# Attention over graph edges: the kept sums of a tile are added in PSUM by TensorE and copied back by ScalarE; expansion first, turned one-hots two quads ahead

**Profile.** One profiled execution on the slowest core, in us unless ns is written; L12 is line 12 of the kernel. 1 busy time (PEld: TensorE's weight loads), 2 busy tenths in 40 slices (PEclk: granted clock), 3 DMA queues, 4 the chain that ended last, 5 costly groups with the idle time before them and its releaser, 6 DMA issues. The chain is left out here.

```text
span 2934.0 us, 48698 instructions
## 1 busy us (share of the span) xinstructions
PE 2171.8 (74%) x10310; PEld 1657.0 (56%) x10311; DVE 1867.3 (64%) x4563; ACT 911.4 (31%) x2132; POOL 1538.8 (52%) x1278
## 2 busy tenths in 40 slices
PE   3577777778777378999995857777777775559990
PEld 2465555556555256777783545555555553459990
DVE  5566767777777553333617668888888875464446
ACT  0112222222221041222322056666666641103232
POOL 0387888888888202777330066666666630015550
PEclk7676778887787587999996979999999996569995
DMA  6666777777777712222126366666666641712225
GB/s 246 149 94 104 119 124 121 123 118 115 132 118 102 182 46 56 55 69 55 56 68 211 112 203 198 190 191 191 196 194 194 191 114 50 274 47 71 70 68 182
DMA packets 257751, 381.34 MB, mean 130 GB/s; under 512 B 36182, under 2 KB 186117, under 8 KB 257413
## 3 DMA queue, kind: packets, MB, share of 16 engines
q0 software_dynamic: 109808, 194.70, 33.1%
q1 hardware_dynamic: 127957, 155.22, 17.3%
q10 hardware_dynamic: 19904, 30.41, 2.9%
HBM read 264.28 MB, written 115.94 MB: 130 GB/s over the span
## 5 line engine op out<-in xcount | busy, mean ns | idle before, releaser
L1148 POOL DMA_INDIRECT sum_tab<-Vs,spot x416 | 704.4, 1693 | 179.0 <-issue 100.8
L2553 POOL DMA_INDIRECT KV<-kv_tab,iS x448 | 460.8, 1029 | 218.7 <-issue 96.0
L1054 PE MATMUL psV<-XN,Bs 128*128 x832 | 314.5, 486 | 161.1 <-issue 135.6
L1054 PEld LDWEIGHTS psV<-XN,Bs 128*128 128x128 f32 x832 | 155.6, 226 | 292.9 <-issue 286.2
L2744 PE MATMUL psO<-msg,hot 128*128 128x264 f32 x896 | 239.4, 413 | 79.6 <-DVE agg L2663 46.8
L2732 PE MATMUL psQ<-Qs,hotT 128*128 x904 | 240.2, 412 | 55.3 <-issue 37.2
L1123 ACT COPY Vs<-psV 128x512 f32<-128x512 f32 x208 | 121.7, 585 | 462.7 <-DMA sum_tab<-Vs,spot 374.6
L2744 PEld LDWEIGHTS psO<-msg,hot 128*128 128x128 f32 x896 | 173.0, 202 | 132.6 <-issue 104.9
L2732 PEld LDWEIGHTS psQ<-Qs,hotT 128*128 128x128 f32 x904 | 169.6, 200 | 108.5 <-issue 81.4
L1535 POOL DMA_INDIRECT ST<-h_tab,src x192 | 183.8, 958 | 58.5 <-issue 58.5
L2286 POOL DMA_INDIRECT xb<-xn_tab,token_of x64 | 62.4, 975 | 250.4 <-POOLq L148 226.5
(11 more groups left out here) (590 smaller groups left out, 4304.4 us busy)
## 6 DMA issues: line engine op xcount, KB each, us to landing
kb<-key_rows SPq DMA_DIRECT2D x104, 256.0 KB, 4.2
lowB<-low_tab SPq DMA_DIRECT2D x30, 512.0 KB, 5.2
sum_tab<-zeros ACTq DMA_DIRECT2D x52, 256.0 KB, 3.0
parts<-sum_tab SPq DMA_DIRECT2D x20, 640.0 KB, 9.6
ye_tab<-Ye SPq DMA_DIRECT2D x20, 640.0 KB, 3.5
Y<-ye_tab SPq DMA_DIRECT2D x20, 640.0 KB, 9.2
lowB<-sort_tab SPq DMA_DIRECT2D x23, 384.0 KB, 6.6
keyB<-sort_tab SPq DMA_DIRECT2D x22, 384.0 KB, 6.1
```

The costliest lines, as they stand in the source:

```text
L1054: ins = nc.tensor.matmul(psV[:, r % 2, x, :], Bs[:, q % 2, 2 * h + x, :], XN[:, bass.ds(t, 1), :].rearrange("p a d -> p (a d)"), start=Tru ...
L1148: pool.indirect_dma_start(out=sum_tabs[k], out_offset=bass.IndirectOffsetOnAxis(ap=spot[:, s, u:u + 1], axis=0), in_=Vs[:, j % VR, :], in_ ...
L2553: pool.indirect_dma_start(out=KV[:, s, u, :], out_offset=None, in_=kv_tab, in_offset=bass.IndirectOffsetOnAxis(ap=iS[:, s, u:u + 1], axis= ...
```

**Old kernel.**

| what | us |
|---|---|
| median of three runs | 2943.14 |
| the profiled execution, its time | 2935.74 |
| its span in the trace | 2934.0 |
| attention stretch (1706 to 2400 us of the span) | 694 |
| in it, TensorE matmuls busy | 518.6 |
| in it, TensorE weight loads busy (they overlap matmuls) | 377.6 |
| in it, VectorE busy | 574.0 |
| in it, ScalarE busy | 431.4 |
| in it, GpSimd busy | 462.3 |
| ScalarE copy of 128x512 fp32 out of PSUM (another stage), one | 0.585 |
| granted TensorE clock in the attention, share of full speed | 0.95 |

**Computes.**

```python
def _L1_gnn_ref(h, src, dst, W_qkv, b_qkv, W_out, b_out):
    ...
    qkv = (h @ W_qkv + b_qkv).reshape(n, 3, H, DH)
    q, k, v = (qkv[:, 0], qkv[:, 1], qkv[:, 2])
    score = jnp.einsum('ehd,ehd->eh', q[dst], k[src]) * SCALE
    mx = jax.ops.segment_max(score, dst, num_segments=n)
    ex = jnp.exp(score - mx[dst])
    denom = jax.ops.segment_sum(ex, dst, num_segments=n)
    attn = ex / denom[dst]
    msg = attn[:, :, None] * v[src]
    h_new = jax.ops.segment_sum(msg, dst, num_segments=n)
    h_out = jnp.transpose(h_new, (0, 2, 1)).reshape(n, DIM)
    return (h_out + h) @ W_out + b_out
```

**Modification.**

`add` moves from VectorE to ScalarE and becomes a copy: TensorE closes each pair's accumulation with a third matmul, the identity times the tile's row of `acc`, and ScalarE copies `psO` over that row. VectorE keeps only the once-a-group rescale of a tile (`regroup`), now after `scores`. In TensorE's step the order was output, ends, exponents, expansion, columns; it is now expansion, exponents, output, ends, columns. ScalarE makes the transposed one-hot two quads ahead and the other one quad ahead, and comes to its copies last in a step. GpSimd no longer waits for `added`, and its wait for `q_read` moves from the second gather of a quad to the third.

```diff
@@ -2546,10 +2546,8 @@
                                     if zero(b) and k >= 3:
                                         pool.wait_ge(q_read, k - 2)
                                     for u in range(QU * j, QU * j + QU):
-                                        if not zero(b) and u % QU == 1:
+                                        if not zero(b) and u % QU == 2:
                                             hold(pool, q_read, q - 1)
-                                        if not zero(b) and u % QU == 2:
-                                            hold(pool, added, 2 * (q - LAG - 3) + 1)
...
+                                t = dve.value_load(tile_u[0:1, bass.ds(2 * n, 1)], min_val=0, max_val=NT - 1)
                                 tile = acc[:, bass.ds(t, 1), :].rearrange("p a (h c) -> p (a h) c", h=H)
                                 v.tensor_tensor(tile, tile, facS[:, :].unsqueeze(2).broadcast_to([P, H, C1]), ALU.mult).then_inc(rescaled, 1)
-
-                        def add(b, k, x, t):
-
-                            n = 2 * (RING * b + k - LAG - 1) + x
-                            hold(dve, outs, n + 1)
-                            if later(n, 1):
-                                hold(dve, added, n)
-                            if x == 0 and (k - LAG - 1) % HP == 0:
-                                hold(dve, rescaled, 2 * b + (k - LAG - 1) // HP + 1)
-                            v.tensor_tensor(row(acc, t), row(acc, t), psO[:, x, 0:AW], ALU.add).then_inc(added, 1)
 
...
                         def weigh(b, k):
                             slot = (k - LAG) % RING
                             s, u = slot // HP, slot % HP * QU
+                            q = RING * b + k - LAG
                             hold(dve, exd, 2 * b + (k - LAG) // HP + 1)
+                            if later(q, 2):
+                                hold(dve, outs, 2 * (q - 1))
                             v.tensor_tensor(msg[:, k % 2, :, :, 0:DH], KV[:, s, u:u + QU, D:2 * D].rearrange("p x (h c) -> p x h c", c=DH),
...
@@ -2675,31 +2663,23 @@
                             j, past = k % HP, began(b, k - HP) and (new or k < HP)
                             summing = began(b, k - LAG - 1)
                             weighing = began(b, k - LAG) and (new or k < LAG)
-                            if summing:
-                                t = tiles_of(b, k)
                             if past and j == 1:
                                 maxima(b, k)
                             if new:
                                 products(b, k)
                             if past and j == 0:
                                 unit_ends(b, k)
-                            if summing and (k - LAG - 1) % HP == 0:
-                                regroup(b, k, t[0])
                             if new:
                                 scores(b, k)
+                            if summing and (k - LAG - 1) % HP == 0:
+                                regroup(b, k)
                             if past and j == 0:
                                 across(b, k, ["rows"])
-                            if summing:
-                                add(b, k, 0, t[0])
                             if past and j == 0:
                                 across(b, k, ["scans"])
-                                if summing:
-                                    add(b, k, 1, t[1])
                                 across(b, k, ["turns"])
                             if weighing:
                                 weigh(b, k)
-                            if summing and not (past and j == 0):
-                                add(b, k, 1, t[1])
 
                         def body(b):
                             c.at(b, PER)
@@ -2738,13 +2718,19 @@
                             hold(pe, hots, q + 1)
                             hold(pe, weighed, q + 1)
                             hold(pe, dens, q + 1)
-                            for x in range(QU):
-                                if x % 2 == 0 and later(q, 1):
-                                    hold(pe, added, 2 * (q - 1) + x // 2 + 1)
-                                ins = nc.tensor.matmul(psO[:, x // 2, 0:AW], hot[:, QU * slot + x, :], msg[:, (k - 1) % 2, x, :, :].rearrange("p h c -> p (h c)"),
-                                                       start=(x % 2 == 0), stop=(x % 2 == 1))
-                                if x % 2:
-                                    ins.then_inc(outs, 1)
+                            for x in range(2):
+                                n = 2 * q + x
+                                t = pe.value_load(tile_u[0:1, bass.ds(2 * n, 1)], min_val=0, max_val=NT - 1)
+                                if later(q, 1):
+                                    hold(pe, added, n - 1)
+                                for u in range(2):
+                                    nc.tensor.matmul(psO[:, x, 0:AW], hot[:, QU * slot + 2 * x + u, :], msg[:, (k - 1) % 2, 2 * x + u, :, :].rearrange("p h c -> p (h c)"),
+                                                     start=(u == 0), stop=False)
+                                if x == 0 and (k - LAG - 1) % HP == 0:
+                                    hold(pe, rescaled, 2 * b + (k - LAG - 1) // HP + 1)
+                                if later(n, 1):
+                                    hold(pe, added, n)
+                                nc.tensor.matmul(psO[:, x, 0:AW], ident[:, :], row(acc, t), start=False, stop=True).then_inc(outs, 1)
 
                         def step(b, k, new=True):
                             j, past = k % HP, began(b, k - HP) and (new or k < HP)
@@ -2754,19 +2740,19 @@
                                 if later(g, 2):
                                     hold(pe, exd, g - 1)
                                 nc.tensor.transpose(psM[:, 0:P], S[:, o, :, :].rearrange("p i h -> p (i h)"), ident[:, :]).then_inc(rows_s, 1)
+                            if new:
+                                expand(b, k)
+                            if past and j == 1:
+                                hold(pe, exps, g)
+                                nc.tensor.matmul(psM[:, 3 * P + 4:3 * P + 4 + H], star[:, 1, :], ident[0:H, 0:H], start=True, stop=False)
+                                nc.tensor.matmul(psM[:, 3 * P + 4:3 * P + 4 + H], star[:, 0, :], diag[:, :], start=False, stop=True)
+                                nc.tensor.transpose(psM[:, P:2 * P], E[:, :], ident[:, :]).then_inc(backs, 1)
                             if began(b, k - LAG - 1):
                                 out(b, k)
                             if past and j == 0:
                                 hold(pe, ends, 2 * g)
                                 nc.tensor.matmul(psM[0:1, P:2 * P], F[:, P - 1:P], ident[:, :], start=True, stop=True)
                                 nc.tensor.matmul(psM[0:1, 2 * P:3 * P], R[:, 0:1], ident[:, :], start=True, stop=True).then_inc(rowed, 1)
-                            if past and j == 1:
-                                hold(pe, exps, g)
-                                nc.tensor.matmul(psM[:, 3 * P + 4:3 * P + 4 + H], star[:, 1, :], ident[0:H, 0:H], start=True, stop=False)
-                                nc.tensor.matmul(psM[:, 3 * P + 4:3 * P + 4 + H], star[:, 0, :], diag[:, :], start=False, stop=True)
-                                nc.tensor.transpose(psM[:, P:2 * P], E[:, :], ident[:, :]).then_inc(backs, 1)
-                            if new:
-                                expand(b, k)
                             if past and j == 0:
                                 hold(pe, carried, 2 * g)
                                 for n in range(2):
...
@@ -2784,26 +2770,37 @@
 
                     @block.scalar
                     def _(act):
-                        def one_hots(b, k):
-
-                            n, at = RING * b + k + 1, (k + 1) % RING * QU
-                            slot, nth = (k + 1) // HP % 2, (n // RING if isinstance(n, int) else b + (k + 1) // RING) + 1
+                        def square_turned(n, slot, i, nth):
+
                             hold(act, low_in[slot], 16 * nth)
                             if later(n, 1):
                                 hold(act, evac, n)
-                            a.activation(awayT[:, :], lowB[:, slot, (k + 1) % HP, :], ACT.Square, bias=iota_part[:, 0:1]).then_inc(squared, 1)
-                            if later(n, 1):
-                                hold(act, hots, n)
-                            if later(n, RING):
-                                hold(act, outs, 2 * (n - RING) + 2)
+                            a.activation(awayT[:, :], lowB[:, slot, i, :], ACT.Square, bias=iota_part[:, 0:1]).then_inc(squared, 1)
+
+                        def one_hots(b, k):
+
+                            m, at = RING * b + k + 1, (k + 1) % RING * QU
+                            n, past = m + 1, 1 + (QU + 1) * m
```

(35 more changed lines are left out.)

**Outcome.** New time over old: 1.071, so slower.

The changed kernel takes 3146.27 us (median of 10, 3137.68 to 3156.4) against 2936.58 us before (median of 10, 2926.1 to 2950.84): 1.071 times as long, 95% interval 1.069 to 1.074, or 210 us more.

What follows compares the result with a forecast made beforehand. TensorE, in every link, was to set the time through bared waits: 16.9 us for steps 0 and 1 plus 5.2 each for 2 and 3, about 27.3 a group, 2.7 more, 75 over 28 groups: 3015 us, range 2950 to 3060.

Steps and rivals of the forecast that it cites:

- The ends are done about 6 us after the scores' turn: TensorE's two matmuls laying out the ends, now behind expansion and output, end about 6 us after the turn of the scores.
- some tenths: ScalarE, going from 3.9 to 4.7 us a quad, can hold the second tile's closing matmul some tenths of a us longer.
- Steps 0 and 1 of a group: First two steps of a group: 8.2 + 4.6 + 0.9 + 3.2 = 16.9 us, where 16.1 us stand before the change.
- TensorE gets 1.0 us of matmuls a quad, 4.0 us a group: Two more matmuls a quad on TensorE raise its work from 18.5 to 22.5 us in a group of 24.6.
- a plain step takes 5.2 us: Steps 2 and 3 of a group go to 5.2 us each, where 8.6 us for both stand before the change.
- TensorE waits 2.2 us for the carry of the maxima: Nothing is left on TensorE while VectorE carries the maxima across: 2.2 us until its columns can start.
- ScalarE has room: ScalarE takes two copies of about 0.4 us a quad, going from 3.9 to 4.7 us busy a quad.
- VectorE is relieved of 3.3 us a group: The change takes two adds of 0.415 us per quad from VectorE, 3.3 us a group.
- the strongest way to the other side: VectorE's relief lets TensorE's waits overlap; its 22.5 us with short gaps give 23.6 us a group, 2915 us; faster: chance 0.17.

**Why the prediction was wrong.**

The direction was right and the size was not: 3015 us was forecast, with at most 3060, and 3146 us measured; +75 us was forecast and +210 came.

The main cause of the measured slowdown is that the kept sums go from TensorE to ScalarE and back within one step: the closing matmul of a step's second pair waits for the copy of its first. With the sums added by VectorE again (and VectorE's program as before), all else as changed, the kernel took 3004 us, 142 us less than the change. With the closing matmuls and copies kept, but the closing matmul not waiting for ScalarE's copy, it took 3046 us, 100 us less. So the larger part of those 142 us is the wait for the copy, not the matmuls. The second cause is TensorE's new order: it cost 64 us together with one-hots and gather waits, and 50 of them came back by one move in that order.

Point by point:

- *The ends are done about 6 us after the scores' turn, and ScalarE's copies hold a closing matmul "some tenths" longer, a term that is not in the sum.* This is the step that failed. Between the two lie an expansion and the outputs with their closing matmuls. In the changed kernel this takes 7.6 us in a plain group (2046.07 to 2053.66) and 10.6 in one with the turn of the loop (2077.13 to 2087.75). With the wait for the copy taken out the same stretch takes 5.7 or 6.3 us in four groups in a row, what was forecast. Steps 0 and 1 of a group, forecast at 16.9 us, took 19.5 and 22.6 us in these two groups.
- *TensorE gets 1.0 us of matmuls a quad, 4.0 us a group, and a plain step takes 5.2 us.* Both were put too low: the closing matmuls are busy 142.4 us over 27 groups, 5.3 us a group, by rows that partly overlap, and a plain step takes 6.09 us, the last of its group 5.65. Here too the wait is at work: without it two such steps took 4.7 and 5.1 us. The wait costs more than its own row, for the tile number of the next expansion is not loaded ahead of it: TensorE stood idle 65.9 us ahead of the expansions; without the wait it was 21.5, and without that load 1.2. The Trainium skill says in "Perfetto Trace Analysis", section Sequencer Loop, that a sequencer reads the next instruction, pushes engine instructions into a queue and executes control instructions itself. The run without the load agrees with it, by those 1.2 us.
- *With the ends behind expansion and output, TensorE waits 2.2 us for the carry of the maxima.* Right in mechanism and size: 2.23 us in the rows, 60 us over 27 groups. The rows it was read from give 2.68 us (2005.30 to 2007.98); taking away the add of 0.41 us that stood between would give nearly 2.2, but the prediction doesn't say so. What it left out is what stands behind the wait. The expansion of the second step took 3.4 to 3.8 us, not 2.0, since the granted clock had fallen: in the windows below it stands at 0.55 there, close to the lower level of 1.2 GHz. With the adds on VectorE the new order, one-hots and gather waits cost 64 us, and 50 of them returned when the first step's expansion was moved back behind the ends.
- *ScalarE has room.* It had on average: 4.5 us busy a quad of 8.1 (481.4 us over 108 quads). But its copies are last in its step, and at the turn of the loop, every other group, its step starts about 3.2 us late. 37 of the 42 us in which the closing matmul waited directly for a copy lie there, in 12 waits. Moving the output forward in the changed kernel made it 42 us slower, for the copies came no earlier and TensorE waited 99.9 us for them.
- *VectorE is relieved of 3.3 us a group, and on the strongest way to the other side its relief lets the waits overlap.* Its busy time fell by 53 us over 27 groups, 2.0 us a group, as the adds had partly overlapped their neighbours. The sooner output did not follow: in the changed kernel VectorE waited 176 us for TensorE's end matmuls, and GpSimd's gathers 248 us for VectorE's weighing.

The rows behind the first point, the start of the scores' turn and the last of the ends: a plain group and one with the turn of the loop in the changed kernel, and below the dots one with the turn and without the wait for the copy.

```profile
2046.07 0.27 PE L2742 MATMUL psM<-ident,S 128*128 128x128 f32 x1
2053.28 0.38 PE L2755 MATMUL psM<-ident,R 128*1 128x128 f32 x2
2077.13 0.30 PE L2742 MATMUL psM<-ident,S 128*128 128x128 f32 x1
2087.37 0.38 PE L2755 MATMUL psM<-ident,R 128*1 128x128 f32 x2
...
2097.08 0.27 PE L2740 MATMUL psM<-ident,S 128*128 128x128 f32 x1
2102.99 0.38 PE L2753 MATMUL psM<-ident,R 128*1 128x128 f32 x2
```

The windows of one group of the changed kernel: the wait for the carry, the expansion behind it, and the output of the second step (columns as above).

```profile
2052.90:2057.10 4.20, 1.33 (x10) 0.77 (x8) 2.91 (x8) 3.39 (x8) 0.00 (x0) 0.98 0.00 0
2057.20:2060.70 3.50, 3.50 (x9) 2.53 (x9) 2.98 (x7) 0.70 (x3) 1.89 (x2) 0.55 0.67 226
2060.70:2065.30 4.60, 4.00 (x18) 2.73 (x17) 3.55 (x4) 1.30 (x6) 2.35 (x4) 1.00 0.65 183
```

TensorE is busy 1.33 us of the first 4.2, and the clock is at 0.98; in the next window it is busy throughout, at 0.55; then the clock is back at 1.00. On this the Trainium skill, "TensorE: Matmul & The Clock Gate", Part 1, says that "the default state is throttled, and activity releases the throttle"; the last two windows agree with it, as the clock is back at 1.00 behind 3.5 us of unbroken work.

The 64 us and the 142 us add up to the whole loss of 206 us (3146.3 less 2940.0), as they must by the way the kernels differ. The evidence for the causes is the 100 us and the 50 us, each from one edit.

The remaining 42 us, between the kernel without the wait (3046) and the one with VectorE's adds (3004), are placed by the traces, though by no edit. The 14 groups without a turn of the loop take 27.1 us in both, so there the closing matmuls and the copies cost no more than VectorE's adds. The 13 groups with it take 3.3 us more each, and in 12 of them ScalarE starts late, by 3.3 us on average. This late start stands in all five kernels whose sums are copied by ScalarE and in none of the three whose sums are added by VectorE. The DMA queue of kind instruction parts the kernels in the same way: 102 packets in each of the five, 41 in each of the three. That suggests that ScalarE's longer program is fetched anew at each turn of the loop, but no run shortened it, so the cause of the late start is not shown.

**What to carry to other kernels.**

Moving work off the fullest engine can lose when it adds a link to an engine that the others wait for; look at who waits for whom around it, not at busy shares. A sum that is read back by the engine that makes it is a loop of two engines. Its wait can also bare what stands behind it, as the load of the next tile number here: count the time from release to the next block, not only the wait's own row. Compare groups with and without a turn of the loop: where they differ, one engine may be late at the turn, and an average over the stretch hides it. When an order is changed so that one chain is served earlier, ask which chain the moved block had been hiding, and what clock the work behind the new gap will run at.

**What the runs showed of the hardware.**

- A gap of 2.2 us on TensorE, 0.57 us of small matmuls and 0.7 us more of idle time were followed by an expansion of 3.55 us instead of 2.0, at a granted clock of 0.55.
- A shorter matmul (0.28 instead of 0.61 us for two records) did not make TensorE less busy, as the granted clock went from 0.90 to 0.82 and the others became longer. Removing a load of 0.6 us a quad had the same company, 0.82. Why less work or fewer gaps went with a lower clock was not tested.
- ScalarE stood idle some 3.2 us once a trip of its loop of two groups, with no releaser in the rows (12 times, 38 to 40 us in all), in each of the five kernels in which it copies the sums; in the three others no such row stands. In the five the DMA queue q14, of kind instruction, moved 102 packets (0.84 MB), in the three 41 (0.34 MB); between 1820 and 2400 us it was 43 in the changed kernel and none in the kernel before. Whether the packets are the cause was not tested.
- VectorE's 211 adds of 0.415 us, 87.5 us by their own lengths, made it only 53 us busier than the kernel without them, as instructions in a row overlap in part.
